# Zeros for the warm-up, smaller first loads and a halved last store in a fused LoRA kernel

### Which function is being tuned?

```python
# x (32, 64, 1024), ids (32,); W, Wr, A, B: first layer; F, lora_A, lora_B, bias, lora_weights: second
# E = 8 experts, R = 16 ranks
base   = x @ W.T
logits = x @ Wr.T + 5.0 * one_hot(ids)
gates  = softmax over the two largest logits, scattered to 8 experts
cond   = base + 2.0 * einsum('bter,bte,eor->bto', x @ A, gates, B)
h      = einsum('bsd,nrd->nbsr', cond, lora_A)
out    = x + cond @ F.T + bias + einsum('nbsr,nor->bso', h, lora_B * (2.0 * lora_weights))
```

### What was edited?

The warm-up matmuls read a 128x128 block of zeros that VectorE sets, three before the coefficient matmul and five behind it, where there were one and four on the identity. The first half of the low-rank factors is loaded as three transfers (B of 256 KB, then A in two of 128 KB) instead of one of 512 KB; the second half stays one transfer and follows. ScalarE and VectorE scale A's first half in the two pieces, and their order among the factors changes. The last quarter is added in two halves; SyncE stores the first, ScalarE's queue the second.

```diff
-WARM_UP = (1, 4)
+WARM_UP = (3, 5)
...
+        blank = at("blank", 112, [P, P])
...
-            load_low_rank(0)
-            load_low_rank(1)
+            sp.dma_start(lora[:, BF_STAGE[0], :], lora_ab[0, :, HALF:2 * HALF]).then_inc(b0_loaded, 16)
+            for q in range(2):
+                sp.dma_start(lora[:, AF_STAGE[0], quarters[q]], lora_ab[0, :, quarters[q]]).then_inc(a0_loaded[q], 16)
             for name in PIECES:
+                if name == "AB1":
+                    sp.dma_start(lora[:, AF_STAGE[1]:BF_STAGE[1] + 1, :].rearrange("p n o -> p (n o)"), lora_ab[1])\
+                      .then_inc(ab1_loaded, 16)
+                    continue
...
-            store(PAIRS - 1, 21, PAIRS)
-            for b in range(2):
-                sp.wait_ge(stored[b], 64 * PAIRS // 2)
+
+            sp.wait_ge(c_done[21], PAIRS)
+            sp.dma_start(out[ROWS // P - 1, :, quarters[0]], x_nat[:, (PAIRS - 1) % 2, 1, quarters[0]])\
+              .then_inc(last_stored, 16)
+            sp.wait_ge(last_stored, 32)
...
         def _(act):
-            def hi_af(h):
-                act.wait_ge(ab_loaded[h], 16)
-                nc.scalar.activation(af_hi[:, halves[h]], lora[:, AF_STAGE[h], :], ACT.Copy, scale=SCALING)\
+            def hi_af0(q):
+                act.wait_ge(a0_loaded[q], 16)
+                nc.scalar.activation(af_hi[:, quarters[q]], lora[:, AF_STAGE[0], quarters[q]], ACT.Copy, scale=SCALING)\
                   .then_inc(af_hi_done, 1)
...
-            hi_af(0)
-            hi_af(1)
-            hi_bf(1)
+            hi_af0(0)
+            hi_af0(1)
+            hi_bf1()
+            hi_af1()
             hi_w("W0")
...
+            act.wait_ge(c_done[21], PAIRS + 1)
+            act.dma_start(out[ROWS // P - 1, :, quarters[1]], x_nat[:, (PAIRS - 1) % 2, 1, quarters[1]])\
+               .then_inc(last_stored, 16)
...
             def add_21(q):
                 dve.wait_ge(rank21, q + 1)
-                add_bank(q, 21, B_BANK, c_done[21])
-
+                if q + 1 < PAIRS:
+                    add_bank(q, 21, B_BANK, c_done[21])
+                    return
+
+                for n in range(2):
+                    half = x_nat[:, q % 2, 1, quarters[n]]
+                    nc.vector.tensor_tensor(half, ps[:, 3 * (q % 2) + B_BANK, quarters[n]], half, add)\
+                      .then_inc(c_done[21], 1)
+
+            nc.vector.memset(blank[:, :], 0.0).then_inc(blank_ready, 1)
             spread_coef()
             hi_bf0()
+            lo_bf(0)
             lo_af(0)
-            lo_bf(0)
+            lo_af(1)
             lo_bf(1)
-            lo_af(1)
+            lo_af(2)
             lo_w_front()
...
-                pe.wait_ge(af_hi_done, c // 4 + 1)
+                pe.wait_ge(af_hi_done, af_at(c))
...
+            pe.wait_ge(blank_ready, 1)
+            for _ in range(WARM_UP[0]):
+                nc.tensor.matmul(ps[:, WARM_BANK, 0:P], blank[:, :], blank[:, :], start=True, stop=True)
             pe.wait_ge(ident_ready, 1)
-            for _ in range(WARM_UP[0]):
-                nc.tensor.matmul(ps[:, WARM_BANK, 0:P], ident[:, :], ident[:, :], start=True, stop=True)
             pe.wait_ge(coef_spread, 1)
             nc.tensor.matmul(ps[:, COEF_BANK, 0:1], coef_wide[0:1, :], ident[0:1, 0:1], start=True, stop=True)\
               .then_inc(coef_turned, 1)
             for _ in range(WARM_UP[1]):
-                nc.tensor.matmul(ps[:, WARM_BANK, 0:P], ident[:, :], ident[:, :], start=True, stop=True)
+                nc.tensor.matmul(ps[:, WARM_BANK, 0:P], blank[:, :], blank[:, :], start=True, stop=True)
```

More of the change, by code:

```diff
@@ L38 @@
 RING = 2
-WARM_UP = (1, 4)
+WARM_UP = (3, 5)
 KB = 1024
 W_RING = ["W0", "W1", "W2", "B", "W3"]
-PIECES = ["W0", "F00", "F01", "F02", "F03", "W1", "F10", "W2", "F11", "F12", "F13", "B", "W3"]
+PIECES = ["AB1", "W0", "F00", "F01", "F02", "F03", "W1", "F10", "W2", "F11", "F12", "F13", "B", "W3"]
 FT_ORDER = [(0, 0), (0, 1), (0, 2), (0, 3), (1, 0), (1, 1), (1, 2), (0, 4), (0, 5), (0, 6), (0, 7),
@@ L214, in adaln_ffn @@
         halves = [slice(h * HALF, (h + 1) * HALF) for h in range(NH)]
+        quarters = [slice(q * HALF // 2, (q + 1) * HALF // 2) for q in range(2)]
         def m_part(p, name, i):
@@ L269, in adaln_ffn @@
         v_loaded = [sem(f"v_loaded{p}") for p in range(KH)]
-        ab_loaded = [sem(f"ab_loaded{h}") for h in range(NH)]
+        b0_loaded, a0_loaded, ab1_loaded = sem("b0_loaded"), [sem(f"a0_loaded{q}") for q in range(2)], sem("ab1_loaded")
         coef_loaded, coef_spread, coef_turned, coef_ready = (sem(n) for n in ("coef_loaded", "coef_spread", "coef_turned",
@@ L277, in adaln_ffn @@
         stored = [sem(f"stored{b}") for b in range(2)]
+        last_stored = sem("last_stored")
         af_hi_done, af_lo_done = sem("af_hi_done"), sem("af_lo_done")
@@ L304, in adaln_ffn @@
         m_hi_done, m_lo_done = sem("m_hi_done"), sem("m_lo_done")
-        ident_zero, ident_ready = sem("ident_zero"), sem("ident_ready")
+        blank_ready, ident_zero, ident_ready = sem("blank_ready"), sem("ident_zero"), sem("ident_ready")
         rank_ready, ids_ready, lang_hit, lang_ready = (sem(n) for n in ("rank_ready", "ids_ready", "lang_hit",
@@ L333, in _ @@
             dram = {f"W{n}": w_blocks[n] for n in range(KH)} | {"B": w_blocks[KD]}
-            def load_low_rank(h):
-                stage = lora[:, AF_STAGE[h]:BF_STAGE[h] + 1, :].rearrange("p n o -> p (n o)")
-                sp.dma_start(stage, lora_ab[h]).then_inc(ab_loaded[h], 16)
             def load_v(p):
@@ L425, in _, with hi_af1, hi_bf1 @@
                     store(q, 12, q + 1)
-            store(PAIRS - 1, 21, PAIRS)
-            for b in range(2):
-                sp.wait_ge(stored[b], 64 * PAIRS // 2)
+            sp.wait_ge(c_done[21], PAIRS)
+            sp.dma_start(out[ROWS // P - 1, :, quarters[0]], x_nat[:, (PAIRS - 1) % 2, 1, quarters[0]])\
+              .then_inc(last_stored, 16)
+            sp.wait_ge(last_stored, 32)
+            sp.wait_ge(stored[0], 64 * PAIRS // 2)
+            sp.wait_ge(stored[1], 64 * PAIRS // 2 - 16)
         @block.scalar
         def _(act):
-            def hi_af(h):
-                act.wait_ge(ab_loaded[h], 16)
-                nc.scalar.activation(af_hi[:, halves[h]], lora[:, AF_STAGE[h], :], ACT.Copy, scale=SCALING)\
+            def hi_af0(q):
+                act.wait_ge(a0_loaded[q], 16)
+                nc.scalar.activation(af_hi[:, quarters[q]], lora[:, AF_STAGE[0], quarters[q]], ACT.Copy, scale=SCALING)\
                   .then_inc(af_hi_done, 1)
-            def hi_bf(h):
+            def hi_af1():
+                act.wait_ge(ab1_loaded, 16)
+                nc.scalar.activation(af_hi[:, halves[1]], lora[:, AF_STAGE[1], :], ACT.Copy, scale=SCALING)\
+                  .then_inc(af_hi_done, 1)
+            def hi_bf1():
                 act.wait_ge(coef_ready, 1)
-                act.wait_ge(ab_loaded[h], 16)
-                nc.scalar.activation(bf_hi[:, halves[h]], lora[:, BF_STAGE[h], :], ACT.Copy, scale=coef[:, 0:1])\
-                  .then_inc(bf_hi_done[h], 1)
+                act.wait_ge(ab1_loaded, 16)
+                nc.scalar.activation(bf_hi[:, halves[1]], lora[:, BF_STAGE[1], :], ACT.Copy, scale=coef[:, 0:1])\
+                  .then_inc(bf_hi_done[1], 1)
             def set_ft(*chunks):
@@ L799, in _, with lo_af @@
             mult, add, sub, eq = ALU.mult, ALU.add, ALU.subtract, ALU.is_equal
[L801 to L804, removed]
+            def lo_af(n):
+                dve.wait_ge(af_hi_done, n + 1)
+                src = lora[:, AF_STAGE[1], :] if n == 2 else lora[:, AF_STAGE[0], quarters[n]]
+                cols = halves[1] if n == 2 else quarters[n]
+                nc.vector.scalar_tensor_tensor(out=af_lo[:, cols], in0=src, scalar=SCALING,
+                                               in1=af_hi[:, cols].bitcast(f32), op0=mult, op1=sub)\
                   .then_inc(af_lo_done, 1)
@@ L817, in hi_bf0 @@
                 dve.wait_ge(coef_ready, 1)
-                dve.wait_ge(ab_loaded[0], 16)
+                dve.wait_ge(b0_loaded, 16)
                 nc.vector.tensor_scalar(bf_hi[:, halves[0]], lora[:, BF_STAGE[0], :], coef[:, 0:1], None, mult)\
@@ L1286, in _, with af_at @@
         def _(pe):
+            def af_at(c):
+                return min(c // 2, 2) + 1
             def ft_open(h, c):
@@ L1303, in ft_close @@
                 cols, dst, on_f = slice(c * P, (c + 1) * P), ps[:, FT_BANK[h, c], :], (h, c) in FT_SET
-                pe.wait_ge(af_lo_done, c // 4 + 1)
+                pe.wait_ge(af_lo_done, af_at(c))
                 nc.tensor.matmul(dst, af_lo[:, cols], bf_hi[:, halves[h]], start=False, stop=False,
```

### Where does the old version spend its time?

One profiled execution on the slowest core, in us unless ns is written; L12 is line 12 of the kernel. 1 busy time (PEld: TensorE's weight loads), 2 busy tenths in 40 slices (PEclk: granted clock), 3 DMA queues, 4 the chain that ended last, 5 costly groups with the idle time before them and its releaser, 6 DMA issues.

```text
span 316.1 us, 4152 instructions
## 1 busy us (share of the span) xinstructions
PE 310.6 (98%) x1484; PEld 260.4 (82%) x1484; DVE 218.4 (69%) x470; ACT 110.0 (35%) x192; POOL 16.9 (5%) x15
## 2 busy tenths in 40 slices
PE   7999999999999999999999999999999999999995
PEld 5878888788888898888988988888888898898884
DVE  3759999998987879978358538808826834862631
ACT  4694747565463544323013203203201311320000
POOL 0137000031101000000000000000000000000000
PEclk9999999999999999999999999999999999999999
DMA  7945206103007326371443154064054143310011
GB/s 283 411 175 178 85 2 201 66 11 122 2 14 255 125 57 220 96 245 59 138 135 130 50 196 155 2 232 166 2 200 152 49 127 138 135 66 33 34 61 74
DMA packets 18390, 38.58 MB, mean 122 GB/s; under 512 B 3010, under 2 KB 4034, under 8 KB 18370
## 3 DMA queue, kind: packets, MB, share of 16 engines
q1 hardware_dynamic: 18368, 38.32, 34.9%
q10 hardware_dynamic: 2, 0.00, 0.0%
HBM read 29.93 MB, written 8.39 MB: 121 GB/s over the span
## 4 chain that ended last, share of the span: by engine, by line
PE 97%; DMA 1%; DVE 0%; ACT 0%; issue 0%
PE ps L1496 48%; PE ps L1359 26%; PE ps L1479 9%; PE ps L1507 2%; PE ps L1506 2%; PE ps L1505 2%; PE ps L1299 2%; PE ps L1308 1%; PE ps L1305 1%; DMA lora<-in_lora_ab 1%; PE ps L1322 1%; PE ps L1330 1%; PE ps L1326 1%; PE ps L1516 1%; DVE x_nat L1006 0%; ACT af_hi L434 0%
## 5 line engine op out<-in xcount | busy, mean ns | idle before, releaser
L1006 DVE TENSOR_TENSOR x_nat<-ps,x_nat 128x512 f32<-128x512 f32 x56 | 38.6, 691 | 73.0 <-PE ps L1507 61.4
L1496 PE MATMUL ps<-diff,x_S 128*128 128x512 f32 x288 | 68.6, 393 | 0.0
L1496 PEld LDWEIGHTS ps<-diff,x_S 128*128 128x128 f32 x288 | 53.5, 188 | 11.0
L1496 PE MATMUL ps<-direct,x_A 128*128 128x512 f32 x192 | 44.8, 389 | 0.0
L1496 PEld LDWEIGHTS ps<-direct,x_A 128*128 128x128 f32 x192 | 36.0, 188 | 7.5
L606 ACT ACTIVATE x_S<-raw_S 128x512 fp32r<-128x512 f32 x32 | 19.2, 627 | 59.8 <-PE ps L1496 44.2
L1479 PEld LDWEIGHTS ps<-aw,raw_A 128*128 128x128 f32 x256 | 30.7, 190 | 0.5
L1479 PE MATMUL ps<-aw,raw_A 128*128 128x136 f32 x256 | 30.9, 279 | 0.0
L1359 PE MATMUL ps<-U_hi,diff 128*128 128x512 f32 x96 | 30.5, 389 | 0.0
L606 ACT ACTIVATE x_A<-raw_A 128x512 fp32r<-128x512 f32 x16 | 9.9, 628 | 41.9 <-PE ps L1496 41.9
L1496 PE MATMUL ps<-direct,x_S 128*128 128x512 f32 x96 | 23.7, 396 | 0.0
(11 more groups left out here) (167 smaller groups left out, 488.2 us busy)
## 6 DMA issues: line engine op xcount, KB each, us to landing
raw_A<-in_xt SPq DMA_DIRECT2D x32, 256.0 KB, 4.1
x_nat<-in_xn SPq DMA_DIRECT2D x16, 512.0 KB, 4.1
out_t<-x_nat SPq DMA_DIRECT2D x32, 256.0 KB, 2.1
f_raw<-in_ffn_w SPq DMA_DIRECT2D x8, 512.0 KB, 7.6
V_raw<-in_w_blocks SPq DMA_DIRECT2D x12, 256.0 KB, 3.4
raw<-in_w_blocks SPq DMA_DIRECT2D x5, 512.0 KB, 5.5
lora<-in_lora_ab SPq DMA_DIRECT2D x2, 512.0 KB, 4.4
X_raw<-in_w_blocks SPq DMA_DIRECT2D x4, 256.0 KB, 4.2
```

The costliest lines, as they stand in the source:

```text
L1006: nc.vector.tensor_tensor(quarter, ps[:, 3 * (q % 2) + bank, :], quarter, add).then_inc(done, 1)
L1496: ins = nc.tensor.matmul(dst, x[:, i, c, :], right(RIGHT[name], c, j), start=(first and n == 0), stop=(n == 3 * KH - 1), skip_group_check= ...
```

### What were the times without the change?

| what | value |
| --- | --- |
| time, median of 3 | 317.55 us |
| profiled execution, its time and its span | 317.94 us, 316.1 us |
| TensorE busy | 310.6 us, 98% |
| VectorE, ScalarE, GpSimd busy | 218.4, 110.0, 16.9 us |
| chain that ended last | TensorE 97%, DMA 1% |
| granted TensorE clock, every stretch read | 1.00 |

### Faster or slower?

The kernel needs nearly the same time, 0.48% more.

The changed kernel is slower by half a per cent: 318.51 us (median of 20 runs, 316.91 to 319.24) against 316.70 us for the kernel before in the same comparison (20 runs, 315.8 to 318.05), ratio 1.0048, 95% interval 1.0035 to 1.0061 (the two medians alone differ by 1.81 us, 0.57%). Its profiled execution took 318.88 us with a span of 317.1.

What follows compares the result with a forecast made beforehand. TensorE, with 97% of the chain of waits, was taken to bound the kernel. Terms -1.7 + 0.1 - 0.1 gave -1.7 us, taken as 1.6 for uncertainty: predicted 315.95 us, range 315.1 to 317.2.

Steps and rivals of the forecast that it cites:

- the chain of Y_hi: TensorE's fourth first-product at 14.29 us needs Y_hi, finished at 12.51; W0 and F loads do not move; gain capped near 1.75.
- the first half's operands: Low-rank operands for the first real matmul, arriving in smaller pieces, should be ready near 4.8 us.
- the first real matmul: TensorE's first real work, at 5.54 us before, does not move: about 0.1 us later.
- an earlier full speed: TensorE's first dozen real matmuls: 0.23 us steps come about 3.4 us earlier, near 7.5 us, saving 1.7 us.
- The warm-up did start near 1.0 us: TensorE's warm-up, begun at 1.52 us before, can start near 1.0 us because zeros need no identity.
- the hole before the first real matmul: TensorE's 0.7 us gap between warm-up and real work goes, as the warm-up keeps it busy until about 5.7 us.
- The halved store: At the end, one 0.69 us addition and a 256 KB store become two halves on two queues: perhaps 0.1 us saved.
- The strongest rival: Small warm-ups do not count as work, the longer warm-up delays full speed: 317.7 us; slower overall was given chance 0.04.

Runs made afterwards that it cites:

- the run in front: The kernel before, unchanged, in the profile taken before the forecast: 317.94 us, span 316.1 us.

### Why was the prediction wrong?

**The main cause.** Splitting the first load of the low-rank factors delayed the loads behind it. In the changed kernel the second half of the factors was issued at 2.11 us instead of 1.18 and landed at 9.02 instead of 6.0; W0 behind it was issued at 2.59 instead of 1.65 and landed near 10.3 instead of 7.3; the first F load, issued at 3.06 instead of 2.11, landed near 11.6 (3.06 + 8.5) instead of 8.6 (2.11 + 6.5). ScalarE began W0's high part at 10.30 instead of 7.32, and TensorE, long at full speed, waited until 13.50 for Y_hi (the high part of F with the chunks added), the operand of the first products with W0. With the split undone and all else kept, the ratio to the kernel before fell from 1.0048 to 0.9997 (0.9987 to 1.0006): the split cost 1.0048 - 0.9997 = 0.5%, 1.6 us (2.0 us between the medians of the two kernels). The split by itself, put into the kernel before, made it slower by 0.66% (0.45 to 0.88), with the same late landing (8.89 us).

**The step that failed.** The forecast capped the gain at 1.75 us by the chain of Y_hi, which "hangs on W0 and F loads, which do not move". The chain was right, but the loads do move: W0 landed 3.0 us later, more than the 1.75 us of slack, and the first F load was issued at 3.06 us instead of 2.11. In all eight profiled runs W0's high part started within 0.1 us of W0's landing. The forecast priced the split only where it was to help, at the first half's operands, and put its cost to the later transfers on the same queue at nothing. Of that cost, two more issues, 0.93 us in all, could be foreseen from issues of about 0.42 us each in the kernel before. And the help did not come: the first real matmul started at 5.30 us with the split and without it.

**How the delay splits.** This is an account of issue and landing, not two causes told apart. 0.93 of the second half's 3.0 us is later issue. The other 2.1 us is slower transfer: 6.91 us from issue to landing instead of 4.8, with 27 GB/s from 4.0 to 4.5 us where the kernel before moved 451. (Profiled again, the kernel before took 4.4 us for this transfer, and the changed kernel with one first load 4.3; against these the transfer lost about 2.5 us.) Two 4 KB loads put between the halves, with the first half undivided, gave an issue at 2.41 us and a landing after 4.92 us; that kernel took 0.27% more than the kernel before. Two pieces of 256 KB instead of three gave a landing after 5.8 us and 0.30% more. A dip stood in both: 44 GB/s from 3.5 to 4.0 us with the 4 KB loads, 131 with two pieces, 393 in the kernel with one first load. So a division of the data is not needed for a dip, nor are rows of 1 KB; each extra transfer ahead made the start later. What stalls the transfers in that stretch was not settled. The pieces were of 256 and 128 KB, and each division of the 512 KB made the start later: the fifth chunk started at 13.16 us with one transfer, at 14.19 with two and at 15.78 with three.

**The second error: a baseline from one run.** The forecast took 1.7 us for an earlier full speed, from a profiled run whose first 12 matmuls went at half speed until about 11.0 us. (By its own steps, 0.43 and 0.23 us, the 3.4 us at half speed that it saw saved are worth 1.6. That the speed would come 3.4 us earlier was the author's estimate: no run shows this figure. The changed kernel had full speed at 6.7 us, 4.3 us sooner than the run in front and 0.4 us sooner than the repeated one.) By the same code the moment of full speed is not fixed: the kernel before, profiled again, reached full speed at 7.1 us and took 316.04 us. The run in front, 317.94 us, was 1.2 us over the median of 316.70 (20 runs), and the 317.55 us that the forecast started from was 0.85 over it. So most of the gain was probably there in ordinary runs; only two runs of that kernel were profiled, so for the others this is not shown. It fits the changed kernel with one first load: its full speed came early (7.4 us), for which the forecast would have paid 1.6 us, and it measured no difference (0.9997). The two fast starts are at one floor. The fifth chunk, with which TensorE goes on behind the first products, started at 13.16 us in that kernel and at 12.78 in the repeated run of before, in both 5.47 us after W0's high part (7.69 and 7.31), and steps of 0.31 to 0.36 us among the first products show TensorE waiting for Y_hi.

**What the profile shows of the clock.** The granted clock column reads 1.00 in every window of the first 24 us of all eight profiled runs, while the step from one 128x512 matmul to the next went from 0.43 to 0.23 us. So the speed is read from the step: "half" stands for 0.43 us, "full" for 0.23, a factor of 1.9. In four kernels with the same zeros warm-up, begun at 1.05 us and followed by real matmuls at 5.30 to 5.44, the step fell at about 6.2, 6.7, 7.4 and 9.2 us; in the two runs of the kernel before at 11.0 and 7.1. That is a spread of 3 us among equal warm-ups. What sets the moment is not shown.

**What held.** The warm-up did start near 1.0 us (1.05), the hole before the first real matmul went, and full speed came early (6.7 us; forecast 7.5). That the zeros brought it is not shown: the old warm-up had it at 7.1 us in one run, and the zeros as late as 9.2 in another kernel. The first real matmul moved from 5.54 to 5.30 us, not 0.1 us later; against the repeated run of before, which had it at 5.16, it did come 0.14 later. The halved store brought 0.06 us (3.12 instead of 3.18 us from the last addition to the end) for the 0.1 forecast, which is not clear of noise: behind the fifth chunk, kernels with the old store differ by 0.11 us among themselves. The strongest rival, small warm-ups that do not raise the speed, with full speed 5.3 us after the first real matmul, was not what happened (6.7 us against 5.30); the kernel got slower by another way.

### What carries over to other kernels?

A load that is cut so that its first part comes sooner can make every load behind it later, here by 3 us: follow the queue to the last load that the start-up needs (here W0), and see whether the first consumer can use the sooner part at all, before booking the gain. Where the start of a kernel varies from run to run, hold the profiled run's time against the median before taking a gain from its rows; here a second profile of the kernel before showed a start 2 us sooner, with most of the time sought already won.

### What did the runs show that was not expected?

- The moment of TensorE's full speed moved by about 4 us between two runs of one kernel (11.0 and 7.1 us), and the rest of the kernel behind the fifth chunk by 0.07 us (301.35 and 301.42).
- SyncE's own issues grew long where the transfers were slow (27 GB/s from 4.0 to 4.5 us, 164 to 5.0, 258 to 6.0): in the changed kernel one issue of an F load, begun at 4.78 us, took 1.38 us, where the first one took 0.43.
- Two loads of 4 KB ahead of a 512 KB load, which moved hardly any data, put that load's landing off by 1.8 us (7.3 instead of 5.5) and left a stretch of 44 GB/s.
- Two waits in place of one ahead of ScalarE's first activation moved its table load of 1.28 us from 1.26 to 6.13 us, behind the load that it waited for; that kernel was slower by 1.28%, the same split with one wait by 0.66%.
